# Both batches of five attention layers run as one sequence of sixteen pairs of heads

## The edit

Each attention layer now has one `attn` stage for both batches. Both projections are placed ahead of it, the layer norm of the second batch between them. The steps, the first pass and its lead run through sixteen pairs without a break at the batch boundary. `qs` and `ks` hold one batch: the second batch's heads 0 to 7 are loaded from the scratch by ScalarE's queue when the first batch's pairs 0 to 3 are done (`LOAD_AT`), heads 8 to 15 at step 1 of the second batch. GpSimd clears the mask rows of `qs` by halves. The values of both batches are kept side by side (`vreg`, rows of 17 instead of 32). The first batch's output product and its update of x stand inside the second batch's steps (`between`). The layer norm of the next layer's first batch also stands in the run; the norm of its second batch now stands after `post` of the second batch and ahead of its projection.

```diff
+LOAD_AT = {"self": 66, "cross": 9, "win": 9, "top": 9}
...
+        out.extend([("proj", name, 0), ("turn", ln[name], 1), ("proj", name, 1)])
...
+        out.append(("attn", name))
...
+            if nxt:
+                out.append(("norm", n, 0))
+                if name != "t2":
+                    out.append(("turn", n, 0))
+            out.append(("post", name, 1))
+            if nxt:
+                if name == "t2":
+                    out.append(("turn", n, 0))
+                out.append(("norm", n, 1))
...
+def both_steps(kind):
+
+    return [(b, i, *step) for b in range(B) for i, step in enumerate(steps_of(kind))]
...
-    units, n_steps = len(first_pass_units(kind)), len(steps_of(kind))
-    tasks = [("p1", p, u) for p in range(HP) for u in range(units)]
+    units, n_steps = len(first_pass_units(kind)), B * len(steps_of(kind))
+    tasks = [("p1", b, p, u) for b in range(B) for p in range(HP) for u in range(units)]
...
+def between(kind):
+
+
+    per = len(steps_of(kind)) // HP
+    first, second = (6, 10) if per > 2 else (0, 1)
+    pair = (HP + 1) if per > 2 else (HP + 3)
+    return {pair * per + first: 0, pair * per + second: 1}
...
-                for i, (p, qh, kt) in enumerate(steps):
-                    scores(i, p, qh, kt)
-                    side(ahead[i])
-                    if qh and i > 1:
-                        values(i - 3)
+                steps = both_steps(kind)
+                for n, (b, i, p, qh, kt) in enumerate(steps):
+                    scores(b, i, p, qh, kt)
+                    side(ahead[n])
+                    if n in between(kind):
+                        post(a, 0, (between(kind)[n],), "first")
+                    if qh and n > 1:
+                        values(n - 3)
...
+                    if i == LOAD_AT[kind] and b == 0:
+                        loads(a, 1, 0)
+                    if i == 1 and b == 1:
+                        loads(a, 1, 1)
...
+            def mask_rows(a, b, m):
+
                 prev = call_before(a, b)
                 if prev:
-                    filled(pool, last_reader(*prev, HP - 1))
+                    filled(pool, last_reader(*prev, 4 * m + 3))
...
+                v = qs[:, 4 * m:4 * m + 4, :].rearrange("p a b -> p (a b)").bitcast(U32)
+                pool.memset(v[ROWM:ROWM + 1, :], 0).then_inc(sem("mzero0"), mark("mzero0", a, b, m))
+                pool.wait_ge(sem("mzero0"), at("mzero0", a, b, m))
+                pool.memset(v[64 + ROWM:64 + ROWM + 1, :], 0).then_inc(sem("mzero"), mark("mzero", a, b, m))
```

More of the change, by code:

```diff
@@ L79, in schedule @@
 def schedule(stop):
[L84 to L88, removed]
+    names = ("x0", "s1", "x1", "m1", "w2", "t2", "m2", "moe")
+    if stop:
+        names = names[:names.index(stop) + 1]
     ln = {name: d["ln"] for name, d in (*ATT.items(), *MLP.items())}
     ln["moe"] = 7
[L91 to L109, removed]
+    out = [("prep",), ("norm", 0, 0), ("mods", 0), ("turn", 0, 0), ("norm", 0, 1)]
+    def calls(name):
+        if ATT[name]["kind"] in ("cross", "top"):
+            out.append(("ckv", name))
+        out.extend([("proj", name, 0), ("turn", ln[name], 1), ("proj", name, 1)])
+        if name == "x0" and len(names) > 1:
+            out.append(("mods", 1))
+        if name == "s1":
+            out.append(("mods", 2))
+        out.append(("attn", name))
@@ new lines, in schedule @@
+    calls("x0")
+    for name, nxt in zip(names, (*names[1:], None)):
+        n = ln.get(nxt)
+        if name in ATT:
+            if nxt:
[7 more added lines that the diff above has]
+                out.append(("norm", n, 1))
+        elif name in MLP:
+            for b in range(B):
+                out.append(("up", name, b))
+                if b == 0:
+                    out.append(("turn", ln[name], 1))
+                elif nxt:
+                    out.append(("turn", n, 0))
+                out.append(("down", name, b))
+                if nxt:
+                    out.append(("norm", n, b))
+        if nxt in ATT:
+            calls(nxt)
+        if nxt == "moe":
+            out.extend([("prep3", "keys"), ("turn", 7, 1)] + [("scores3", b) for b in range(B)] + [("prep3", "values")]
+                       + [("evidence", b) for b in range(B)] + [("router", b) for b in range(B)])
+            parts = [(b_, r) for b_ in range(B) for r in range(2)]
@@ L118, in body @@
                     out.append((stage, b_, r))
[L119 to L155, removed]
     return out
@@ L188, in side_plan @@
         order = [(start, j) for j in range(lead)] + [(row, 0) for row in ahead]
-        for p in range(HP):
-            after = (p + 1) * units - 1 + (2 if kind == "self" else 1)
+        for n in range(B * HP):
+            after = (n + 1) * units - 1 + (2 if kind == "self" else 1)
             row, _ = order[min(after, len(order) - 1)]
             j = row.index(tasks[after]) + 1 if after < len(tasks) else len(row)
-            row.insert(j, ("t", p))
+            row.insert(j, ("t", *divmod(n, HP)))
     return start, ahead
+def between(kind):
[3 more added lines that the diff above has]
+    return {pair * per + first: 0, pair * per + second: 1}
 def build(nc, ins, out, marks, stop=None):
@@ L249, in build @@
         mv = sb("mv", [P, TB, 2], F32)
-        vare = sb("vare", [P, TB], F32)
-        rstd = sb("rstd", [P, TB], F32)
-        mhalf = sb("mhalf", [P, TB], F32)
+        vare = cols[:, 108:116]
+        rstd = cols[:, 116:124]
         m16 = sb("m16", [P, MP, 2, TB], F16)
@@ L274, in build, with vs_at, vs_head @@
         US = 8 * S
-        vsf = vs[:].rearrange("p a b c -> p (a b c)")
+        vsf = vreg[:]
+        def vs_at(a, b, t):
+            lo = (VBUF if ATT[a]["kind"] in ("self", "win") and b == 1 else 0) + t * H * (D + 1)
+            return vsf[:, lo:lo + H * (D + 1)].rearrange("p (h d) -> p h d", h=H)
+        def vs_head(a, b, t, h):
+            lo = (VBUF if ATT[a]["kind"] in ("self", "win") and b == 1 else 0) + (t * H + h) * (D + 1)
+            return vsf[:, lo:lo + 32]
         top_p = [vsf[:, 1024 + i * US:1024 + (i + 1) * US] for i in range(4)]
@@ L302, in build @@
                     split_no[(s[1], t, s[2], m)] = len(split_no)
-        relaxed = [s for s, following in zip(sched, sched[1:]) if s[0] == "norm" and following[0] == "attn" and following[1] != "t2"]
+        relaxed = [s for s, before in zip(sched[1:], sched) if s[0] == "norm" and before[0] == "attn" and before[1] != "t2"]
         def xn_sem(i, b):
@@ L310, in build @@
         ln_calls = [("ln", *s[1:]) for s in sched if s[0] == "turn"]
-        calls = [(s[1], s[2]) for s in sched if s[0] == "attn"]
+        calls = [(s[1], b) for s in sched if s[0] == "attn" for b in range(B)]
         step_no, group_no = {}, {}
@@ L377, in calls_before_mlp, with landed @@
             return {"m1": ("x1", B - 1), "m2": ("t2", B - 1)}.get(m)
+        def landed(t, b, m):
+            return f"{t}in{m}" + ("_act" if m == 0 and b == 1 else "")
         def stack_in(eng, t, a, b, m, n):
@@ L686, in side, with scores @@
                         if t[0] == "t":
-                            turn(t[1])
+                            turn(*t[1:])
                         else:
-                            first_pass(t[1], t[2])
-                def scores(i, p, qh, kt):
+                            first_pass(*t[1:])
+                def scores(b, i, p, qh, kt):
                     if kind == "top":
@@ L713, in scores, with values @@
                         mm.then_inc(sem(f"full{k}"), 1)
-                def values(i):
-                    p, _, kt = steps[i]
+                def values(n):
+                    b, i, p, _, kt = steps[n]
                     if kt == 0:
@@ L738, in values @@
                                 vt = kt if kind == "self" else b
-                                mm = pe.matmul(o[32 * c:32 * c + 32, :], vs[0:nk, vt, 2 * p + j, :], e[qh][0:nk, j, :], start=(kt == 0),
+                                mm = pe.matmul(o[32 * c:32 * c + 32, :], vs_head(a, b, vt, 2 * p + j)[0:nk, :], e[qh][0:nk, j, :], start=(kt == 0),
                                                stop=(kind != "self" or kt == TB - 1), tile_position=(0, 32 * c))
@@ L744, in attn, with post @@
                 side(start)
-                steps = steps_of(kind)
-                for i, (p, qh, kt) in enumerate(steps):
-                    scores(i, p, qh, kt)
-                    side(ahead[i])
-                    if qh and i > 1:
-                        values(i - 3)
+                steps = both_steps(kind)
[6 more added lines that the diff above has]
+                        values(n - 3)
                 values(len(steps) - 2)
-            def post(a, b):
+            def post(a, b, halves_=(0, 1), ring_=None):
                 wo = att_views(a)[2]
[L756 to L760, removed]
+                if 0 in halves_:
+                    pe.wait_ge(sem("ld_" + a), at("ld_" + a, "all"))
+                    for g in range(2):
```

(106 more changed lines are left out.)

87 lines of the change are left out of this document (46 added, 41 removed).

## The program it belongs to

```python
def self_attention(x):                       # s1; x0 and x1 take k, v from the 77 context rows
    h = ln(x) * (1 + scale) + shift
    q, k, v = split(h @ W_qkv + b_qkv)       # 16 heads of 16 channels
    p = softmax(q @ k.T / sqrt(16))          # w2: within windows of 128 rows
    return x + gate * ((p @ v) @ W_proj + b_proj)   # t2: softmax of the 16 largest scores only
```

## Baseline

| what | value |
|---|---|
| time, median of 3 runs | 1864.94 us (1858.21 to 1873.96) |
| profiled execution: time | 1863.68 us |
| profiled execution: span | 1861.9 us |
| TensorE (PE) busy | 1382.9 us (74%) |
| VectorE (DVE) busy | 1248.3 us (67%) |
| ScalarE (ACT) busy | 701.7 us (38%) |
| GpSimd (POOL) busy | 526.3 us (28%) |
| s1 maxima, L1332 on DVE, 256 of them | 301.0 us busy, 1223 ns each |
| exponentials, L1045 on ACT, 704 of them | 365.5 us busy, idle before them 354.8 us |

### Its profile

The page is one execution under the profiler, slowest core; times in us unless marked ns, Lnnn a source line. Parts: engine busy times, 40 slices in busy tenths (PEclk is TensorE's granted clock), DMA queues, the critical chain, the costliest instruction groups (busy, mean ns, idle before and its releaser), DMA issues. The chain is left out here.

```text
span 1861.9 us, 25932 instructions
## 1 busy us (share of the span) xinstructions
PE 1382.9 (74%) x9073; PEld 715.4 (38%) x9073; DVE 1248.3 (67%) x3124; ACT 701.7 (38%) x1204; POOL 526.3 (28%) x388
## 2 busy tenths in 40 slices
PE   2687868887678887778886765355347898999997
PEld 2432611112311114325564443233224456655565
DVE  8566388993789946675537476996997965434443
ACT  0243125776057773335423231332332221334431
POOL 6344125001030003432306533763762700000000
PEclk9765768999789997658995757557568999899998
DMA  5413501000600003221034523003003200000000
GB/s 174 117 53 61 133 15 54 7 7 9 113 4 7 7 6 81 64 51 34 1 76 82 138 40 77 1 10 71 1 9 111 80 1 12 2 1 12 12 12 12
DMA packets 57858, 81.75 MB, mean 44 GB/s; under 512 B 18557, under 2 KB 29058, under 8 KB 57474
## 3 DMA queue, kind: packets, MB, share of 16 engines
q1 hardware_dynamic: 43906, 55.09, 11.7%
q10 hardware_dynamic: 10272, 13.47, 4.4%
q0 software_dynamic: 3552, 11.54, 2.1%
HBM read 52.05 MB, written 17.25 MB: 37 GB/s over the span
## 5 line engine op out<-in xcount | busy, mean ns | idle before, releaser
L1045 ACT ACTIVATE area<-psum 128x512 f32<-128x512 f32 (+1 forms) x704 | 365.5, 599 | 354.8 <-PE psum L711 298.3
L1332 DVE TENSOR_REDUCE mhalves<-psum 128x2 f16<-128x1024 f32 x256 | 301.0, 1223 | 30.3 <-PE psum L661 29.5
L739 PE MATMUL psum<-area,vs 128*32 128x512 f32 (+1 forms) x1408 | 229.5, 730 | 90.8 <-DVE area L1399 90.5
L711 PE MATMUL psum<-qs,ks 49*128 49x512 f16 (+1 forms) x640 | 200.3, 449 | 57.5 <-ACT area L1045 41.5
L1668 POOL TENSOR_SCALAR vare<-mv 128x8 f32<-128x8 f32 x16 | 4.0, 248 | 593.0 <-DVE mv L1285 529.4
L711 PEld LDWEIGHTS psum<-qs,ks 49*128 49x128 f16 (+1 forms) x640 | 49.4, 103 | 294.1 <-issue 135.4
L661 PE MATMUL psum<-ks,qs 49*128 49x512 f16 x512 | 126.1, 427 | 35.4 <-DVE mhalves L1332 33.8
L526 PE MATMUL psum<-ht,wm 128*128 128x512 f16 x576 | 131.2, 390 | 14.1 <-ACT area L1073 8.2
L1704 POOL MEMSET qs<- 1x4096 uint32 x10 | 35.0, 3504 | 330.2 <-PE psum L711 313.5
L1334 DVE TENSOR_REDUCE m<-psum 128x8 f16<-128x616 f32 (+1 forms) x96 | 88.3, 937 | 47.6 <-PE psum L669 46.9
L526 PE MATMUL psum<-wm,area 128*128 128x256 f16 (+1 forms) x904 | 113.4, 287 | 7.5 <-DVE area L1572 2.4
(11 more groups left out here) (207 smaller groups left out, 2441.0 us busy)
## 6 DMA issues: line engine op xcount, KB each, us to landing
scratch<-area SPq DMA_DIRECT2D x28, 512.0 KB, 5.5
ht<-onorm SPq DMA_DIRECT2D x288, 32.0 KB, 2.0
qs<-scratch SPq DMA_DIRECT2D x60, 128.0 KB, 4.2
qs<-scratch ACTq DMA_DIRECT2D x60, 128.0 KB, 4.7
ks<-scratch SPq DMA_DIRECT2D x24, 128.0 KB, 4.1
ks<-scratch ACTq DMA_DIRECT2D x24, 128.0 KB, 7.6
stage<-in_L_xcond_w_m_dram POOLq DMA_DIRECT2D x12, 256.0 KB, 3.3
stage<-in_L_xcond_e_w_dram POOLq DMA_DIRECT2D x12, 256.0 KB, 3.1
```

The lines of the kernel that those rows point to most:

```text
L711: mm = pe.matmul(sl[k][0:nk, :], ks[lo:lo + HALF, 2 * p + j, at_:at_ + nk], qs[lo:lo + HALF, p, qh * 512:(qh + 1) * 512], start=True, stop ...
L739: mm = pe.matmul(o[32 * c:32 * c + 32, :], vs[0:nk, vt, 2 * p + j, :], e[qh][0:nk, j, :], start=(kt == 0), stop=(kind != "self" or kt == T ...
L1045: act.activation(to, src[0:nk, 0:512], ACT.Exp, scale=SCALE).then_inc(free(("s", a, b, i, j)), 1)
L1332: dve.tensor_reduce(mhalves[:, p % 2, n, :, t:t + 1], src, AX.X, ALU.max, negate=True).then_inc(free(("p1", a, b, p, u)), 1)
```

## Timing with the edit

New time over old: 1.0139, so slower.

| | before | after |
|---|---|---|
| median time | 1864.59 us | 1893.38 us (1883.72 to 1894.40) |
| profiled execution: span | 1861.9 us | 1892.6 us |
| TensorE busy | 1382.9 us | 1398.3 us |
| VectorE busy | 1248.3 us | 1252.7 us |
| ScalarE: exponentials busy, idle before them | 365.5, 354.8 us | 365.9, 372.2 us |

The kernel is slower: the ratio of after to before is 1.0139, 95% interval 1.0084 to 1.0193. The work is nearly the same, and it waits more.

The account below looks back on a forecast made before the run. VectorE was taken to bound s1's steady part. Net gains of 32 us in s1, 24 in three short layers and 18 in t2 made 74, less 4 for boundaries: 1865 - 70 = 1795 us, 8 chances in 10 for 1745 to 1840.

Parts of the forecast that it names:

- VectorE's idle time around the change of batch: In s1, 43 us of 60 idle from 420 to 480 us; with the wait up to 490 us, about 53 us go.
- 161 us gross: Gains before charges: about 53 us in s1, a handover of about 30 in each short layer, 18 in t2.
- ScalarE's wait of 33.42 us: Change of batch in s1: ScalarE waits 33.42 us more for its next exponential, at 514.22 us.
- two stalls of 6 us in each short layer: Cross and windowed layers: reloads of `qs`, issued about one step before they are needed, stall about 6 us each.
- the product and update: Inside s1's run: 6 us charged for the update of x.
- 15 for s1's projection: s1's second projection, now ahead of the first pass, costs 15 us; part of it covers the first batch's loads.
- 10 for projection and norm in each of three short layers: Cross and windowed layers: projection and later norm of the second batch take 10 us back from the handover.
- 4 for the boundaries between layers: 4 us given back because the next projection no longer fills the end of a run.
- The way to the other side: Short-run reloads stall 15 us six times, second norm exposed 12 us at five boundaries: about 1885 us; slower by over 1%: 0.05.
- gross gain of 131 us: The gross gain against which the slower case set its 150 us of costs, giving about 1885 us.

Follow-up runs that it names:

- order alone: Kernel after, with the previous layer's second product and the second norm placed behind the first projection ahead of s1, x1 and t2: 1879.88 us, ratio to before 1.0066.

## Looking back

### Why the prediction was wrong

The prediction was 1795 us, 70 us faster; measured were 1893 us, 29 us slower than 1865.

- **Main cause of the outcome: what lay between the two batches was moved, not removed, and in its new places it costs more.** The runs, from the first pair of heads to the last of a layer, became 89 us shorter in all five layers together; what lies outside them, above all the stretches ahead of each run's first pair (the fronts), became 120 us longer. Three costs of the new places were priced alone: reading the second batch's q and k back into the single `qs` and `ks` inside the run (51 us: with these reads left out the kernel took 1842 us and was 1.4% faster than before); the first batch's output product inside the run (45 us there, 13 us in the old place, so some 32 us more); and the second batch's norm and projection, which now wait ahead of each run for the previous layer's last product (39 us came back where the norm was freed from that in three layers, 13.5 of them by order alone). Without the first or without the third the kernel is faster than before, clear of the noise; the second is about as large as the loss of 29 us, but its 32 us are uncertain by about 15.

- **Right in kind, too small in size: the gap between the batches closes.** The prediction read VectorE's idle time around the change of batch as the gain. From the last pair of batch 0 to the first of batch 1, s1 now takes 28.6 us instead of 95.3, x0 4.4 instead of 43.2, t2 14.0 instead of 85.2. This gain was undersized, not oversized: I counted 161 us gross (53 for s1, 30 for each of three short layers, 18 for t2), and the runs became 89 us shorter although they hold the reloads and the product; leaving these out shortened the runs by a further 55 and 48 us, which makes about 190 us if the two add up (they were not left out together). One reading was off without entering the sum: ScalarE's wait of 33.42 us, read as coming on top of VectorE's gap, began at 480.8 us and lies in part inside it.

- **Failed: the terms for what the run takes in.** For reading the second batch's q and k back inside the run I charged two stalls of 6 us in each short layer (x0, x1, w2) and none in s1. Without the reloads the runs fell by 8.2 us in x0 and 10.7 in x1, which is near 12, but by 20.2 in w2, which reads q and k, and by 16.4 in s1. In s1 it is not the data that comes late: ScalarE, whose queue issues twelve transfers, makes no exponentials for 5.7 us at the first reload, and after the second such hole (4.65 us) TensorE's granted clock was 0.58 from 500 to 520 us, near the lower of its levels of 1.2 and 2.4 GHz, where steady stretches show 1.00. Moved to SyncE's queue the reloads cost s1 nothing and the short layers more, 1896 us in all, so no single queue is to blame. For the product and update I charged 6 us in s1 and nothing elsewhere; leaving both out took 45 us off over five layers. A step of TensorE that was hidden behind a wait for DRAM became a hole in the chain of scores, exponentials and maxima: in s1, two of 3.7 us.

- **Failed most: the fronts.** I charged 49 us for them: 15 for s1's projection, 10 for projection and norm in each of three short layers, 4 for the boundaries between layers. They grew by 116 us. The prediction saw that the next projection no longer fills the end of a run, but priced it at 4 us in all. The chain it did not follow begins with the last pair of the layer before: transfer of its outputs, output product, update of x, statistics, norm, transposition, second projection, eviction, and only then the first pass. Before, only the first batch's share stood there, and its input had been ready since the middle of the run; the second batch's share stood in the gap between the two batches of the next run. In the front of x1 it is 50 us from the transposition of the first batch to the first maxima, against 24 before. With the norm freed from the layer before, the fronts of s1, x1 and t2 became 32.5 us shorter. The 15 us for s1's projection were of the right size: with the norm freed, s1's front was still 14.9 us longer than before.

- **The way to the other side** that was named (full stalls at each reload, and the second norm exposed at every boundary: 1885 us) is what happened in kind, but its nearness in time to 1893 us is partly luck. It set 150 us against a gross gain of 131 us, while the terms of the forecast add up to 161; with these it would have come out at 1854 us, faster than before. It counted 90 us for the reloads, where 51 came back without them, 60 us for the norm, where 25 us were measured in three layers, and nothing for the output product. Slower got 5 chances in 100. Its two conditions could have been read before: `qs` is one buffer, which a reload can fill only once its last reader is done, and a front that needs both batches needs the previous layer's last product.

Not settled: the fronts grew by 116 us, of which 32.5 went from the three fronts in which the second norm was freed. The rest, 83 us, stands with the moved work itself (turn, projection, eviction and store of the second batch): 14.9, 17.1 and 13.3 us in the fronts of s1, x1 and t2 with the norm freed, 15.7 in x0, ahead of which there is no attention layer to wait for, and 22.0 in w2. That is about 15 us a layer, but no run priced it alone.

### What to carry to other kernels

Before two loops are joined, list what stood between them and ask for each piece what it was hidden behind there, and what stands still in its new place; a product that cost 13 us in a gap cost 45 us inside a busy chain. Moving all inputs ahead of the joined loop makes its first step depend on the very last step of the stage before, while separate loops let one half run ahead. And a loop that runs on over a single buffer needs the buffer's last reader and its next reader further apart than a load takes: in x0 a reload was used about 8.5 us after its first transfer was issued, with a pair every 4.4 us, and each one was a stall, while with pairs of 22.8 us in s1 and 14.0 in t2 the data was there in time.

### What the runs showed of the hardware

- Issuing took time on the engine whose queue it was: the last four of six transfers of q took ScalarE's queue 2.43 us in x0, and twelve in s1 kept its exponentials waiting 5.73 us, about half a microsecond for each. On SyncE's queue six took 2.68 us.
- A short hole can cost more than its length, and two like holes need not cost the same. At the first reload of s1 TensorE was idle for 5.45 us; its granted clock was 0.50 from 403 to 406 us and 1.00 again from 409, and the pair became 6.0 us longer. At the second it was idle for 3.82 us; the clock was 0.50 from 498 and still so from 510 to 515 us, with TensorE busy all of these 5 us, and two pairs became 10.4 us longer together. From 500 to 520 us VectorE was busy 14.23 us instead of the 18.17 of a steady stretch. With the reloads left out the run showed 1.00 from 480 to 500 us, with VectorE at 18.48. Stretches of the kernel after, columns as above:

```profile
403.00:406.00 3.00, 2.96 (x13) 0.47 (x15) 1.82 (x2) 1.46 (x3) 0.00 (x0) 0.50 1.09 140
...
409.00:412.00 3.00, 2.68 (x24) 0.64 (x21) 2.67 (x3) 2.06 (x4) 0.00 (x0) 1.00 0.05 11
...
498.00:501.00 3.00, 2.01 (x7) 0.36 (x7) 1.72 (x2) 2.60 (x6) 0.00 (x0) 0.50 1.06 142
...
510.00:515.00 5.00, 5.00 (x24) 0.61 (x16) 3.28 (x3) 2.06 (x4) 0.00 (x0) 0.50 0.00 0
```
